# MPNN over blocks, with the edges' own terms made in preparation and scattered to slot order

### Which function is being tuned?

```python
def _L3_gnn_ref(node_state, edge_index, edge_state, global_state, Wm1, bm1, Wm2, bm2, Wu1, bu1, Wu2, bu2, ln_g, ln_b):
    ...
    src, dst = (edge_index[0], edge_index[1])
    g_edges = jnp.broadcast_to(global_state[None, :], (num_edges, GLOB_D))
    msg_in = jnp.concatenate([node_state[src], edge_state, g_edges], axis=-1)
    messages = _linear(jax.nn.relu(_linear(msg_in, Wm1, bm1)), Wm2, bm2)
    aggregated = jax.ops.segment_sum(messages, dst, num_segments=num_nodes)
    degree = jax.ops.segment_sum(jnp.ones((num_edges,), node_state.dtype), dst, num_segments=num_nodes)
    aggregated = aggregated / jnp.maximum(degree, 1.0)[:, None]
    ...

x = _layernorm(x + _L0_gnn_ref(x, edge_index, edge_weight, ...))      # GCN
x = _layernorm(x + _L1_gnn_ref(x, edge_index, edge_type_8, ...))      # GGNN, two typed layers
x = _layernorm(x + _L2_gnn_ref(x, edge_index, ...))                   # GAT
x = _layernorm(x + _L3_gnn_ref(x, edge_index, edge_attr_64, ...))     # MPNN
```

### Which lines change?

- Preparation: for each item, TensorE multiplies the edge attributes by `W_M1E` in four steps (two before and two behind the products that were there), ScalarE copies the results out of PSUM, and SyncE stores them in `et_d` in edge order. A list `si_d` holds each edge's slot. The array `wt_early` serves as scratch there and is loaded later.
- GCN block pass: 49 DMAs issued by ScalarE write zeros over `es_tiles` (307328 rows of 512 bytes).
- Typed passes: SyncE loads 16 x 128 rows of `et_d` for each tile, and GpSimd scatters them to `es_d` by 16 indirect DMAs, through `X`; x itself is stored in DRAM at the end of GCN and loaded at the end of GGNN.
- MPNN: a block pass (as `heads`; the edges' terms are loaded for each tile in four parts, VectorE adds, ScalarE does the relu in place), then `aggregate` for the overflow alone, with the same end.

```diff
@@ -136,6 +139,11 @@
     msg_d = dram("msg_d", [NPAD, D])
+    x1_d = dram("x1_d", [P, NPAD])
+    si_d = dram("si_d", [P, NG * GC], I32)
+    et_d = dram("et_d", [P, NG * GC, D])
+    es_d = dram("es_d", [NSLOT + NG * GE, D])
+    es_tiles = es_d[0:NSLOT].rearrange("(i r j) f -> i r (j f)", r=P, j=NT)
     dst2_d = dram("dst2_d", [NG, GE], I32)
@@ -586,20 +600,54 @@
             fields_blank, ends_out, cleaned = sems("prep", "fields_blank ends_out cleaned")
-            KEY_STEPS, RANK_STEPS, ADD_STEPS = 5, 8, 2
+            attr_in = sems("prep", "attr_in0 attr_in1")
+            terms_out = sems("prep", "terms_out0 terms_out1")
+            term_ready, term_taken, terms_done, spares, si_ready = sems("prep", "term_ready term_taken terms_done spares si_ready")
+            KEY_STEPS, RANK_STEPS, ADD_STEPS = 6, 8, 2
             STEPS = KEY_STEPS + RANK_STEPS + ADD_STEPS
...
                     sp.wait_ge(zeroed, 1)
-                    with sp.Fori(0, n) as i:
+
+                    def group(s):
+                        passed(sp, tick)
+                        return sp.value_load(itm[0:1, s % SL, 2:3], min_val=0, max_val=NG - 1)
+
+                    def store_terms(k, s, h):
+                        cols = (GC - 6) if h == 0 else 6
+                        sp.wait_ge(term_taken, k * 4 + 2 * h + 12)
+                        sp.wait_ge(terms_out[h], k * 16 + 48)
+                        sp.dma_start(et_d[:, ds(group(s) * GC + h * (GC - 6), cols), :].rearrange("p c f -> p (c f)"),
+                                     terms[:, h * (GC - 6) * D:(h * (GC - 6) + cols) * D]).then_inc(terms_out[h], 16)
+
+                    def turn(i, begun):
                         for s in range(SL):
-                            sp.wait_ge(done, i * SL + s + 1)
-                            sp.dma_start(itm[:, s, :], items_d[ds(i * SL + s, 1), :].to_broadcast([P, 4])
+                            k = i * SL + s
+                            sp.wait_ge(done, k + 1)
+                            sp.dma_start(itm[:, s, :], items_d[ds(k, 1), :].to_broadcast([P, 4])
                                          ).then_inc(item_ready[s], 16)
+                            if begun or s >= 2:
+                                store_terms(k - 2, s - 2, 1)
+                            sp.wait_ge(item_ready[s], i * 16 + 16)
+                            sp.dma_start(attrs[:, s % 2].rearrange("p q n -> p (q n)"),
+                                         edge_attr[ds(group(s), 1)].rearrange("a p n -> (a p) n")).then_inc(attr_in[s % 2], 16)
+                            if begun or s >= 1:
+                                store_terms(k - 1, s - 1, 0)
+
+                    turn(0, False)
+                    with sp.Fori(1, n) as i:
+                        turn(i, True)
+                    store_terms(n * SL - 2, SL - 2, 1)
+                    store_terms(n * SL - 1, SL - 1, 0)
+                    store_terms(n * SL - 1, SL - 1, 1)
+                    for h in range(2):
+                        sp.wait_ge(terms_out[h], n * (16 * SL) + 48)
                     sp.wait_ge(final, 1)
                     sp.dma_start(tf_d, RECS[:, 0:2, :]).then_inc(ends_out, 16)
+                    sp.wait_ge(si_ready, 1)
+                    sp.dma_start(si_d, SI).then_inc(slots_out, 16)
                     sp.wait_ge(cleaned, 1)
@@ -643,11 +691,22 @@
                             passed(pool, tick)
+                    pool.wait_ge(terms_done, 1)
+                    pool.iota(spare_rows, [[P, NG * GC]], base=NSLOT, channel_multiplier=1,
+                              allow_small_or_imprecise_dtypes=True).then_inc(spares, 1)
 
...
                     act.wait_ge(fields_blank, 1)
+
+                    def take_terms(k, h):
+                        act.wait_ge(terms_out[h], k * 16 + 48)
+                        for st in (2 * h, 2 * h + 1):
+                            a, b = ET_STEPS[st]
+                            act.wait_ge(term_ready, k * 4 + st + 1)
+                            act.copy(terms[:, a * 2 * D:b * 2 * D], tbank[st % 2][:, 0:(b - a) * 2 * D]).then_inc(term_taken, 1)
+
                     n = act.value_load(turns_to[0:1, NCH:NCH + 1], min_val=1, max_val=KCAP // SL)
@@ -659,7 +718,13 @@
                                                          scale=fld[:, par, f, c:c + 1])
+                                if c == 4:
+                                    take_terms(k, 0)
                             ins.then_inc(scaled, 1)
+                            take_terms(k, 1)
+                    act.wait_ge(term_taken, n * (4 * SL) + 10)
+                    passed(act, tick)
+                    act.sem_inc(terms_done, 1)
                     for q in range(NTQ):
@@ -818,6 +888,14 @@
                     dve.sem_inc(over_ready, 1)
+                    own.step(V.tensor_single_scalar(SI, dstI[:], 7, op=ALU.arith_shift_right))
+                    own.step(V.scalar_tensor_tensor(out=SIF, in0=SI, scalar=float(P - 1), in1=RK[:], op0=ALU.mult, op1=ALU.add))
+                    own.step(V.scalar_tensor_tensor(out=SIF, in0=SIF, scalar=float(NT), in1=KEY0[:], op0=ALU.mult, op1=ALU.add))
+                    own.step(V.tensor_scalar(SI, RK[:], float(P), 1e7, ALU.is_ge, ALU.mult))
+                    own.step(V.tensor_tensor(out=SIF, in0=SIF, in1=SI, op=ALU.max))
+                    dve.wait_ge(spares, 1)
+                    own.step(V.tensor_tensor(out=SI, in0=SIF, in1=spare_rows, op=ALU.min))
+                    dve.sem_inc(si_ready, 1)
                     dve.wait_ge(rooted, 1)
@@ -880,6 +958,18 @@
 
+                    def edge_terms(i, s, h):
+                        k = i * SL + s
+                        if h == 0:
+                            pe.wait_ge(attr_in[s % 2], i * (16 * SL // 2) + s // 2 * 16 + 16)
+                        for st in (2 * h, 2 * h + 1):
+                            pe.wait_ge(term_taken, k * 4 + st + 9)
+                            a, b = ET_STEPS[st]
+                            for q in range(a, b):
+                                mm = pe.matmul(tbank[st % 2][:, (q - a) * 2 * D:(q - a + 1) * 2 * D], attrs[:, s % 2, q, :],
+                                               W(W_M1E, 2), start=True, stop=True)
+                            mm.then_inc(term_ready, 1)
+
                     pe.wait_ge(zeroed, 1)
@@ -892,11 +982,14 @@
                             k = i * SL + s
+                            edge_terms(i, s, 0)
                             ranks(i, s)
                             place(k - 1, (s - 1) % SL)
+                            edge_terms(i, s, 1)
                             degrees(k, s)
...
                     pe.wait_ge(final, 1)
+                    pe.wait_ge(terms_done, 1)
                     for t in range(NT):
@@ -1471,12 +1565,18 @@
                     recd = RECS[:, 1, :]
+                    blank = sb(ctx, f"{name}_blank", [P, NB // 8])
+                elif edge_own:
+                    rowsb = HB[:].bitcast(BF16).rearrange("p (a n) -> p a n", a=2)
                 else:
...
                 hd = sb(ctx, f"{name}_hd", [P, 2, HU[-1], P])
-                msg = sb(ctx, f"{name}_msg", [P, 2, HU[-1], P])
+                if edge_own:
+                    et = sb(ctx, f"{name}_et", [P, len(HU), HU[-1], P])
+                else:
+                    msg = sb(ctx, f"{name}_msg", [P, 2, HU[-1], P])
                 GP = ps(ctx, f"{name}_GP", [P, 8, 512])
@@ -1506,7 +1610,14 @@
                                          ).then_inc(rows_in[ip], 16)
-                            if not gcn:
+                            if edge_own:
+                                for u in range(U):
+                                    if not (isinstance(n, int) and n == 0 and ip == 0):
+                                        sp.wait_ge(added, n * W2 + ip * U + u - 1)
+                                    sp.dma_start(et[:, u, 0:HU[u]].rearrange("p b f -> p (b f)"),
+                                                 es_tiles[ds(n * 2 + ip, 1), :, first_of[u] * D:(first_of[u] + HU[u]) * D]
+                                                 .rearrange("i r n -> (i r) n")).then_inc(et_in[u], 16)
+                            elif not gcn:
                                 sp.wait_ge(weighed, n * W2 + (ip + 1) * U)
@@ -1581,11 +1696,18 @@
                             at, nb = first_of[u], HU[u]
-                            if u == 0 and not gcn:
+                            if u == 0 and not gcn and not edge_own:
                                 dve.wait_ge(ex_in[ip], n * 16 + 16)
                             dve.wait_ge(got, n * W2 + v + 3)
-                            dve.wait_ge(added, n * W2 + v + 1)
-                            if gcn:
+                            if edge_own:
+                                dve.wait_ge(et_in[u], n * 32 + ip * 16 + 16)
+                            else:
+                                dve.wait_ge(added, n * W2 + v + 1)
+                            if edge_own:
```

(134 more changed lines are left out.)

13 lines of the change are left out of this document (9 added, 4 removed).

### What did one profiled run look like?

The page is one execution under the profiler, slowest core; times in us unless marked ns, Lnnn a source line. Parts: engine busy times, 40 slices in busy tenths (PEclk is TensorE's granted clock), DMA queues, the critical chain, the costliest instruction groups (busy, mean ns, idle before and its releaser), DMA issues. The chain is left out here.

```text
span 11397.4 us, 254912 instructions
## 1 busy us (share of the span) xinstructions
PE 8226.0 (72%) x95364; PEld 6365.6 (56%) x95365; DVE 7104.3 (62%) x12009; ACT 3097.7 (27%) x6858; POOL 2209.4 (19%) x3018
## 2 busy tenths in 40 slices
PE   4666636998699999589999957869993444444444
PEld 3333326998466666356666636869992333333333
DVE  7888888887666666366666637978884222222223
ACT  3666621000344444144444412310000101101111
POOL 2122100000000000100000101320003655655563
PEclk7777757998799999799999975569995666666666
DMA  1000003222111111011111105832221222222222
GB/s 44 0 0 0 0 19 79 85 84 92 57 53 56 53 55 53 22 60 55 56 53 56 51 2 210 303 141 95 94 83 50 63 56 58 66 55 55 57 66 55
DMA packets 265483, 738.31 MB, mean 65 GB/s; under 512 B 108553, under 2 KB 172083, under 8 KB 245875
## 3 DMA queue, kind: packets, MB, share of 16 engines
q1 hardware_dynamic: 185795, 602.99, 15.5%
q0 software_dynamic: 57792, 116.87, 4.4%
q10 hardware_dynamic: 21744, 16.38, 0.4%
HBM read 696.67 MB, written 39.39 MB: 65 GB/s over the span
## 5 line engine op out<-in xcount | busy, mean ns | idle before, releaser
L1893 PE MATMUL typed_GP<-typed_hd,typed_Gb 128*128 128x256 bf16 x15288 | 1942.7, 274 | 0.0
L1289 POOL DMA_INDIRECT mpnn_edges_G<-msg_d,mpnn_edges_rid x1568 | 1482.8, 946 | 1244.0 <-DVE mpnn_edges_rid L1301 780.9
L1828 ACT CAST typed_Gb<-typed_GP 128x768 bf16<-128x768 f32 (+1 forms) x1568 | 1336.6, 852 | 1275.8 <-PE typed_GP L1874 700.0
L1893 PEld LDWEIGHTS typed_GP<-typed_hd,typed_Gb 128*128 128x128 bf16 x15288 | 1367.0, 98 | 554.9 <-issue 250.6
L1780 DVE TENSOR_TENSOR typed_hd<-typed_recv,typed_iota2b 128x768 bf16<-128x768 bf16 (+1 forms) x1568 | 927.5, 592 | 651.5 <-PE typed_GP L1893 651.2
L1790 DVE CAST typed_Gb<-typed_GP 128x384 bf16<-128x384 f32 (+1 forms) x1568 | 926.1, 591 | 322.0 <-PE typed_GP L1878 166.5
L1874 PE MATMUL typed_GP<-typed_H,typed_hsT 128*32 128x384 bf16 x18816 | 1054.4, 330 | 66.6 <-ACT typed_H L1821 66.6
L1450 PE MATMUL mpnn_edges_PS<-mpnn_edges_OH,mpnn_edges_G 128*128 128x128 f32 x3136 | 596.6, 331 | 697.5 <-issue 481.2
L660 ACT ACTIVATE prep_OJF<-prep_OJ,prep_fld 128x98 bf16<-128x98 bf16 x3136 | 848.9, 362 | 549.6 <-DVE prep_OJ L715 549.6
L1450 PEld LDWEIGHTS mpnn_edges_PS<-mpnn_edges_OH,mpnn_edges_G 128*128 128x128 f32 x3136 | 534.4, 238 | 799.6 <-issue 604.2
L1404 PE MATMUL mpnn_edges_PS<-wt_late,mpnn_edges_at 128*128 128x256 f32 x1568 | 542.7, 470 | 603.6 <-issue 413.0
(11 more groups left out here) (550 smaller groups left out, 13100.3 us busy)
## 6 DMA issues: line engine op xcount, KB each, us to landing
typed_rows<-slott_d SPq DMA_DIRECT2D x196, 832.0 KB
ba_rows<-slot_d SPq DMA_DIRECT2D x49, 3136.0 KB
HB<-slot_d SPq DMA_DIRECT2D x49, 1568.0 KB
heads_rows<-slot_d SPq DMA_DIRECT2D x49, 1568.0 KB
mpnn_edges_at<-in_edge_attr SPq DMA_DIRECT2D x112, 448.0 KB
mpnn_edges_G<-msg_d,mpnn_edges_rid POOLq DMA_INDIRECT x1568
exb_d<-ba_exi ACTq DMA_DIRECT2D x49, 196.0 KB
heads_exr<-exb_d SPq DMA_DIRECT2D x49, 196.0 KB
```

The source lines that it names most:

```text
L1289: pool.indirect_dma_start(G[:, s, c, :], None, table, bass.IndirectOffsetOnAxis(ap=rid[:, s, c:c + 1].bitcast(U32), axis=0)).then_inc(gath ...
L1828: act.copy(Gb[:, par, 0:2, 0:w], GP[:, 3 * par:3 * par + 2, 0:w]).then_inc(evA, 1)
L1893: mm = pe.matmul(agg(a), gathered(par, ch, k), hd[:, par, ch, :], start=q0 == 0 and ch == 0 and k == 0, stop=False, skip_group_check=True)
```

### How long did it take before?

| what | value |
|---|---|
| median of 3 runs | 11401.1 us (11399.99 to 11402.76) |
| profiled execution | 11399.14 us, span 11397.4 us |
| TensorE matmul busy | 8226.0 us (72%) |
| VectorE busy | 7104.3 us (62%) |
| ScalarE busy | 3097.7 us (27%) |
| GpSimd busy | 2209.4 us (19%) |
| mean granted TensorE clock | 0.807 |
| bytes moved | 738.31 MB |

### What did the forecast say?

The MPNN stage was taken as bounded by GpSimd's gathers, its replacement pass by TensorE. From 11401 us, 1314 us saved and 235 us added (160, 25, 20, 30) gave 10322 us; predicted 10320 us, between 10150 and 10620 us.

### Did it help?

Change in run time: +4.8%.

The changed kernel takes 11944.16 us (median of 8 runs, 11935.57 to 11951.97) against 11401.12 us before (8 runs, 11399.98 to 11406.31). The ratio is 1.0475, with a 95% interval of 1.0464 to 1.0487: it is slower by 4.75%. The profiled execution has a span of 11953.4 us, 556.0 us above that of before.

What follows compares the result with a forecast made beforehand.

Steps and rivals of the forecast that it cites:

- the one on the scatters: Typed passes: 16 scatters a tile at 1.25 us take 20 us of a 31 us tile, hidden; 20 us added in all.
- waiting between items and chunk ends: MPNN stage before: 1568 gathers fill 1960 us of 2664 us; the rest is waiting between items and seven chunk ends.
- a way to the slower side: Typed passes: VectorE's bf16 work starves descriptor writing, scatters take 3 us or more, time 11600 us; slower had chance 0.04.
- The MPNN: MPNN stage: 2664 us become 1350 us, with block pass 1000, chunk ends some 300 and overflow gathers 50; saves 1314 us.
- Preparation: Preparation: edge products, 600 us of records on TensorE with 518 us free, add 160 us; slot indices add 25 us.
- Blanking 157 MB in the GCN pass: First block pass: blanking takes it from 90 to 250 GB/s and adds 30 us.

### Why was the prediction wrong?

The forecast was 10320 us and the measured time is 11944 us. The main cause: 16 indirect scatters of GpSimd issued one after another, 0.30 us apart, stop TensorE, and in the typed passes TensorE was the full engine. Both typed layers went from 3524.8 to 5375.9 us, +1851 us, more than the 1359 us that the MPNN gave back. With a wait before each scatter, so that most stand 1.6 to 2.3 us apart, the typed layers took 3524.9 us and the kernel 10110.7 us; with the scatters left out it took 10103.5 us.

The step that failed is the one on the scatters: 16 a tile at 1.25 us would take 20 us of a tile of 31 us, in which TensorE is full and GpSimd nearly empty, and so be hidden, at a cost of 20 us in all. The length of a run was right: 16 at 1.27 us. (A tile was 32.5 us, as its overflow gathers show; the 31 us came from a stretch that holds some 47 of the 49 tiles.) Hidden the scatters were not: they cost 1851 us. The step took two engines as independent because neither works on the other's data. The page of before spoke against it. In its MPNN stage GpSimd issued gathers at the same 0.30 us spacing, and TensorE's two groups there had idle times of 697.5 and 603.6 us, of which 481.2 and 413.0 us ended by "issue", that is, by nothing. The forecast put the time that the gathers do not fill down to waiting between items and chunk ends, and drew nothing from this idle time. Up close, in the timeline of the kernel before, a product takes 0.37 us and the next comes 2.43 us later, although both belong to one group in front of which alone TensorE waits for its rows:

```profile
9601.31 0.37 PE L1450 MATMUL mpnn_edges_PS<-mpnn_edges_OH,mpnn_edges_G 128*128 128x128 f32 x1 [2.43 <-issue]
9602.15 0.94 POOL L1289 DMA_INDIRECT mpnn_edges_G<-msg_d,mpnn_edges_rid  x1 [0.30 <-issue]
...
9604.11 0.37 PE L1450 MATMUL mpnn_edges_PS<-mpnn_edges_OH,mpnn_edges_G 128*128 128x128 f32 x1 [2.43 <-issue]
```

These transfers are gathers, so it is not scatters alone that do this. But the first 12 us of that run of gathers, from 9569.64 to 9581.7 us, have TensorE's products beside them in whole groups: a short look could have shown the overlap as free.

The prediction also named a way to the slower side: VectorE's bf16 work starves the writing of the scatters' descriptors, each takes 3 us or more, a tile over 48 us and the time 11600 us. Its size came near the result by luck; its mechanism is not what happened. In the changed kernel the median scatter takes 0.97 us, and VectorE stands still for most of a run; the engine held up is TensorE, not GpSimd. With the scatters spaced and VectorE busy they took 1.28 us. The Trainium skill, page "SBUF — State Buffer", section "SBUF: two separate sides", says that GpSimd can't write descriptors while VectorE runs an instruction in a two-port mode. The 1.28 against 0.97 us may be that, which no run here tells; it cost nothing.

The other terms:

- The MPNN. Forecast was a saving of 1314 us, with a block pass of 1000 us, 300 us for seven chunk ends and 50 us for the overflow. The stretch behind the heads pass fell by 1359 us, the block pass took 946 us, and from its last product to the end are 338 us. The mechanism and the size held.
- Preparation. Forecast were 160 us for the edges' products, with 600 us of work on TensorE as the tighter engine, and 25 us for the list of slots; the start of the GCN pass came 41.7 us later. TensorE's busy time between 150 and 1500 us rose from 869 to 1044 us, for two reasons. The 600 us were the sum of 1568 records, and these overlap: 1506 of them are 372 us of busy time. And the granted clock was 0.91 there instead of 0.74, and the old products became shorter: those of 128 x 490 took 463 ns instead of 549 ns. VectorE stayed the busier engine, with 1171 of 1350 us.
- Blanking 157 MB in the GCN pass was priced at 30 us; the pass became 14.2 us longer, with the DMA rate at 245 GB/s.

Without the stop, with a wait before each scatter, the kernel took 10110.7 us: 11% less than before, and below the forecast range of 10150 to 10620 us as well, mainly because preparation grew by 42 us and not by 185 us.

What in the machine the run of indirect transfers takes from TensorE stays open. Not bandwidth: SyncE's queue wrote the same bytes at no cost, and the DMA engines were busy for 0.14 of the time. Not the issue of GpSimd's queue as such, as far as a run of 9 us shows: 16 plain transfers back to back cost nothing. Not the place in TensorE's program: a run that began later in the tile stopped it too, and a tile took 47.3 us.

A run costs nothing at first, and then TensorE gets through single products only. In the runs that were looked at from near, that began after 6 us in the changed kernel, after 9 us in the kernel whose run began later, and after 12 us in the MPNN stage of before. It looks as if TensorE lived on a store of instructions that isn't refilled. The Trainium skill, page "Runtime: NRT & Kernel Launch", section "Instruction fetch mechanics", says that each sequencer fetches its instructions through a DMA queue of its own. The trace does not bear out that such fetches are held up. From 3200 to 5500 us of the changed kernel, some 44 tiles that each hold a stop, the DMA view has

```profile
q1 hardware_dynamic: 19152, 121.97, 14.3%
q0 software_dynamic: 24418, 50.05, 7.1%
q14 instruction: 6, 0.05, 0.0%
```

The other instruction queue of the page, q8, has no packet there, and six packets of q14 and none of q8 lie between 3200 and 4600 us of the kernel with spaced scatters, where TensorE runs at full pace. So most tiles are run without any fetch that the trace records, with the stop and without it, and what is held up remains a guess.

### What carries over to other kernels?

Idle time on "issue" of an engine, while another engine issues a dense run of transfers, may not be slack: ask what the run would do to it where it is the full engine. Work moved under a saturated engine can be called free only if a stretch of the profile shows the two kinds of work side by side at full pace, and for as long as they will be; here the first 6 to 12 us of a run looked free. Where indirect transfers of GpSimd must run beside TensorE, tie each to the progress of the tile, so that a pause follows it; here one wait in front of each was worth 1833 us (11944.2 to 10110.7 us).

### What did the runs show of the hardware that had not been expected?

- In the changed kernel, 17 indirect transfers of GpSimd (128 rows of 512 bytes for the scatters, 1.27 us apart, 0.30 us between them) let TensorE run for about 6 us and then bring it to a stop, which ended 3 to 5 us behind the start of the last in the tile that was looked at; a tile went from 32.5 to 51 to 53 us. The same number, most of them 1.6 to 2.3 us apart, costs TensorE nothing (typed layers 3524.9 us). In four runs of 4 they cost 4.5 us a tile.
- Neither 16 plain transfers of GpSimd's queue (0.54 us each) nor 16 of SyncE's, of the same pieces, do this (typed layers 3520.9 and 3523.7 us).
- The stop carries a second cost: TensorE's clock falls to 1.2 GHz (0.50 granted), and the first products behind it take 2.74 instead of 1.48 us.
- With TensorE's gaps in preparation partly filled its granted clock was 0.91 instead of 0.74, and the old products were shorter, so that 372 us of new products and the list of slots cost 42 us in all.
